# Attention values of two heads in two column groups of one PSUM bank, with the sums of probabilities in separate matmuls

### Which function is being tuned?

```python
# x: 8 x 2048 x 1024; 16 heads of 64 columns, one key and one value head for all
def _L0_attn_ref(x, gamma, Wq, Wkv, Wo):
    ...
    xn = layer_norm(x, gamma)
    q = xn @ Wq
    kv = kv_input @ Wkv
    k, v = jnp.split(kv, 2, axis=-1)
    q = q.reshape(B, S, HEADS, DIM_HEAD).transpose(0, 2, 1, 3) * SCALE
    sim = jnp.einsum('bhid,bjd->bhij', q, k)
    ...
    sim = jnp.where(j_idx > i_idx, neg, sim)
    attn = jax.nn.softmax(sim, axis=-1)
    out = jnp.einsum('bhij,bjd->bhid', attn, v)
    out = out.transpose(0, 2, 1, 3).reshape(B, S, HEADS * DIM_HEAD)
    return out @ Wo
...
    x = x + 0.5 * _L0_ffn_ref(_layernorm(x, axis=-1), L0_ffn_W_fc, L0_ffn_W_proj)
    x = x + _L0_attn_ref(_layernorm(x, axis=-1), L0_attn_gamma, L0_attn_Wq, L0_attn_Wkv, L0_attn_Wo)
    x = x + 0.5 * _L0_ffn_ref(_layernorm(x, axis=-1), L0_ffn_W_fc, L0_ffn_W_proj)
```

### Which lines change?

The weights of an AV matmul are now the 64 columns of values alone. Both heads' products go to one bank, the first head to partitions 0 to 63 and the second to partitions 64 to 127. The sums of probabilities are made by matmuls of their own (SM), with 64 columns of ones as weights, into the other bank in the same two halves. For units off the diagonal VectorE first adds the probabilities of unit u+1 to those of u (PA), and one SM serves both; diagonal units get an SM each. NMA takes one logarithm of 128 partitions instead of two of 64, NMV one multiplication. The slots are built anew: a slot holds the AS of two units, the AV of the two before them, and the SM that is due, with a slot for NMV between.

```diff
--- before.py
+++ after.py
@@ -28,11 +28,8 @@
 NSX = 3
 PIECE = 1024
 PIECES = 4096 // PIECE
-AV_LAG = 2
 FIRST_LEAD = 8
 FIRST_AT = 3
-TOGETHER = 2
-NM_LAG = 2
 
 
 def chunks_of(tb):
@@ -53,39 +50,32 @@
 
 def attention_slots(units):
 
+    groups = [(u, u + 1) for u in units if u % 2 == 0]
     slots = []
-    waiting = []
     scale = []
-    free_from = 0
-    todo = list(units)
-    at = 0
-    next_scores = 0
-    while todo or waiting or scale:
-        at += 1
-        slot = [("NMV", *pair) for pair, since in scale if at - since >= NM_LAG]
-        if slot:
-            free_from = at + 1
-            scale = []
-        if todo and len(waiting) + TOGETHER <= NPT and at >= next_scores:
-            for u in todo[:TOGETHER]:
-                waiting.append((u, at))
-                slot.append(("AS", u))
-            todo = todo[TOGETHER:]
-            next_scores = at + TOGETHER
-        for _ in range(2):
-            if not waiting or scale:
-                break
-            u = waiting[0][0]
-            if at - waiting[0][1] < (AV_LAG + 1 if u in DIAG_NO else AV_LAG):
-                break
-            if UNITS[u][2] == 0 and at < free_from:
-                break
-            waiting.pop(0)
-            slot.append(("AV", u))
-            if UNITS[u][2] == chunks_of(UNITS[u][0]) - 1:
-                slot.append(("NMA", *UNITS[u][:2]))
-                scale.append((UNITS[u][:2], at))
+    added = []
+    for i in range(len(groups) + 1):
+        slots.append([("NMV", *pair) for pair in scale])
+        scale = []
+        slot = []
+        if i < len(groups):
+            slot += [("AS", u) for u in groups[i]]
+        if i:
+            group = groups[i - 1]
+            slot += [("AV", u) for u in group]
+            slot += [("SM", u) for u in added]
+            added = []
+            if group[0] in DIAG_NO:
+                slot += [("SM", u) for u in group]
+            else:
+                slot.append(("PA", group[0]))
+                added = [group[0]]
+            tb, pc, j = UNITS[group[1]]
+            if j == chunks_of(tb) - 1:
+                slot.append(("NMA", tb, pc))
+                scale.append((tb, pc))
         slots.append(slot)
+    slots.append([("NMV", *pair) for pair in scale])
     return slots
 
 
@@ -417,6 +407,15 @@
 Q_NO = numbered("Q", lambda s: s[1:3], lambda s: s[3] == 1)
 WO_NO = numbered("WO")
 NM_NO = numbered("NMA")
+SM_NO = numbered("SM")
+PA_NO = numbered("PA")
+
+
+def sum_of(u):
+
+    return SM_NO[(u if u in DIAG_NO else u - u % 2,)]
+
+
 SX_NO = {k: n - 1 for k, n in numbered("SXL").items()}
 LN_SEQ = list(FIN_NO)
 WB_NO = {}
@@ -657,6 +656,8 @@
         a_ex = sem("a_ex")
         p_mk = sem("p_mk")
         t_av = sem("t_av")
+        v_pa = sem("v_pa")
+        t_sm = sem("t_sm")
         a_nm = sem("a_nm")
         v_nm = sem("v_nm")
         t_wo = sem("t_wo")
@@ -733,7 +734,7 @@
                             E.wait_ge(a_mu, fins)
                             E.wait_ge(v_var, fins)
                         if steps_before(step, "NMV"):
-                            E.wait_ge(v_nm, 2 * steps_before(step, "NMV"))
+                            E.wait_ge(v_nm, steps_before(step, "NMV"))
                     if (ln, tb) in CAST_BY_VECTOR:
                         E.wait_ge(v_cs, CS_V[step[1:]])
                     else:
@@ -857,22 +858,34 @@
                     if j == 0:
                         E.wait_ge(v_vt, tb + 1)
                         if NM_NO[(tb, pc)] > 1:
-                            E.wait_ge(v_nm, 2 * (NM_NO[(tb, pc)] - 1))
+                            E.wait_ge(v_nm, NM_NO[(tb, pc)] - 1)
                         E.wait_ge(a_mu, steps_before(step, "FIN"))
                         E.wait_ge(v_var, steps_before(step, "FIN"))
                     E.wait_ge(a_ex, u + 1)
                     if u in DIAG_NO:
                         E.wait_ge(p_mk, DIAG_NO[u] + 1)
                     last = j == chunks_of(tb) - 1
-                    E.matmul(OA[:, o:512], VA[:, j * 128 + 64:j * 128 + 192], p_t(u, 0, o),
+                    v = VA[:, j * 128 + 64:j * 128 + 128]
+                    E.matmul(OA[0:64, o:512], v, p_t(u, 0, o),
                              start=(j == 0), stop=last, skip_group_check=True)
-                    E.matmul(OB[:, o:512], VA[:, j * 128:j * 128 + 128], p_t(u, 1, o),
+                    E.matmul(OA[64:128, o:512], v, p_t(u, 1, o),
                              start=(j == 0), stop=last, skip_group_check=True).then_inc(t_av, 1)
+                elif kind == "SM":
+                    u = step[1]
+                    tb, pc, j = UNITS[u]
+                    o = first_col(u)
+                    if u not in DIAG_NO:
+                        E.wait_ge(v_pa, PA_NO[(u,)])
+                    last = j == chunks_of(tb) - 1
+                    E.matmul(OB[0:64, o:512], ONE[:, 0:64], p_t(u, 0, o),
+                             start=(j == 0), stop=last, skip_group_check=True)
+                    E.matmul(OB[64:128, o:512], ONE[:, 0:64], p_t(u, 1, o),
+                             start=(j == 0), stop=last, skip_group_check=True).then_inc(t_sm, 1)
                 elif kind == "WO":
                     _, tb, dc = step
                     n = CHUNK_NO[chunk_of(step)]
                     E.wait_ge(*chunk_in(n))
-                    E.wait_ge(v_nm, 2 * NM_NO[(tb, NP - 1)])
+                    E.wait_ge(v_nm, NM_NO[(tb, NP - 1)])
                     E.wait_ge(*free_of(G_BEFORE[("WO", tb, dc)]))
                     bank = g_bank(("WO", tb, dc))
                     for pc in range(NP):
@@ -1024,10 +1037,15 @@
                 elif kind == "NMV":
                     _, tb, pc = step
                     n = NM_NO[(tb, pc)]
-                    E.wait_ge(a_nm, 3 * n)
+                    E.wait_ge(a_nm, 2 * n)
                     E.wait_ge(t_q, Q_NO[(tb, NP - 1)])
-                    E.tensor_mul(ao_t(tb, pc, 0, 64), OA[0:64, :], T2[0:64, :]).then_inc(v_nm, 1)
-                    E.tensor_mul(ao_t(tb, pc, 64, 64), OB[64:128, :], T2[64:128, :]).then_inc(v_nm, 1)
+                    E.wait_ge(t_av, UNIT[(tb, pc, chunks_of(tb) - 1)] + 1)
+                    E.tensor_mul(ao_t(tb, pc), OA[:], T2[:]).then_inc(v_nm, 1)
+                elif kind == "PA":
+                    u = step[1]
+                    E.wait_ge(a_ex, u + 2)
+                    E.wait_ge(t_av, u + 2)
+                    E.tensor_add(p_both(u, 0, 512), p_both(u, 0, 512), p_both(u + 1, 0, 512)).then_inc(v_pa, 1)
                 elif kind == "WO":
                     _, tb, dc = step
                     E.wait_ge(t_wo, WO_NO[(tb, dc)])
@@ -1127,19 +1145,19 @@
                         E.wait_ge(*x_applied(1, 1 if u == 0 else 2, DC - 2))
                         E.wait_ge(*x_applied(1, 1 if u == 0 else 2, DC - 1))
                     if u >= NPT:
+                        E.wait_ge(t_sm, sum_of(u - NPT))
                         E.wait_ge(t_av, u - NPT + 1)
                     E.activation(p_both(u, o, 512 - o), s_both(u, o), AF.Exp,
                                  bias=NCB[:, tb * 8 + pc:tb * 8 + pc + 1]).then_inc(a_ex, 1)
                 elif kind == "NMA":
                     _, tb, pc = step
                     n = NM_NO[(tb, pc)]
-                    E.wait_ge(t_av, UNIT[(tb, pc, chunks_of(tb) - 1)] + 1)
+                    E.wait_ge(t_sm, SM_NO[(UNIT[(tb, pc, chunks_of(tb) - 1)],)])
                     E.wait_ge(v_q, Q_NO[(2 * (tb // 2) + 1, NP - 1)])
                     if n > 1:
-                        E.wait_ge(v_nm, 2 * (n - 1))
-                    E.activation(T2[0:64, :], OA[64:128, :], AF.Ln).then_inc(a_nm, 1)
-                    E.activation(T2[64:128, :], OB[0:64, :], AF.Ln).then_inc(a_nm, 1)
-                    E.wait_ge(a_nm, 3 * n - 1)
+                        E.wait_ge(v_nm, n - 1)
+                    E.activation(T2[:], OB[:], AF.Ln).then_inc(a_nm, 1)
+                    E.wait_ge(a_nm, 2 * n - 1)
                     E.activation(T2[:], T2[:], AF.Exp, scale=-1.0).then_inc(a_nm, 1)
 
         def sync_program(E):
@@ -1150,7 +1168,7 @@
                     if (ln, tb) == (0, 1) and dc == 0:
                         E.wait_ge(*chunk_in(0))
                     if (ln, tb) == (1, 2) and dc == 0:
-                        E.wait_ge(t_av, UNITS_UPTO[2])
+                        E.wait_ge(t_sm, sum_of(UNITS_UPTO[2] - 1))
                     if (ln, tb) in HOME_BEFORE:
                         before = HOME_BEFORE[(ln, tb)]
                         E.wait_ge(*x_applied(*before, dc))
```

### What does the profiler show before the change?

How to read it: one execution, slowest core, us unless ns; L and a number is a source line. 1 busy time by engine, 2 the same in 40 slices (tenths; PEclk the granted TensorE clock), 3 DMA queues, 4 the chain that set the end, 5 groups by cost and what they waited for, 6 DMA issues and landing times.

```text
span 1401.4 us, 20522 instructions; the slowest of 8 cores (1385.9 to 1401.4 us)
## 1 busy us (share of the span) xinstructions
PE 1297.3 (93%) x6168; PEld 546.8 (39%) x6168; DVE 630.1 (45%) x1040; ACT 585.1 (42%) x829; POOL 192.6 (14%) x255
## 2 busy tenths in 40 slices
PE   4999999989888899899889999899999999999997
PEld 1444444433333333344334333333433333344443
DVE  3422477754223245547664323344356211357246
ACT  3333211034366645713132656556455677511300
POOL 0100212122022113113120011010021011110000
PEclk8999999999999999999999999999999999999999
DMA  8796495631641564576634211132444221377463
GB/s 179 131 209 158 80 225 149 143 122 62 111 130 31 143 203 138 164 225 200 201 111 137 78 31 61 60 107 77 135 128 144 76 91 62 128 213 230 151 182 118
DMA packets 96167, 186.51 MB, mean 133 GB/s; under 512 B 5440, under 2 KB 5824, under 8 KB 96064
## 3 DMA queue, kind: packets, MB, share of 16 engines
q1 hardware_dynamic: 83072, 159.67, 36.2%
q0 software_dynamic: 12992, 25.53, 11.6%
HBM read 166.40 MB, written 44.04 MB: 150 GB/s over the span
## 4 chain that ended last, share of the span: by engine, by line
PE 78%; ACT 6%; issue 6%; DVE 5%; DMA 3%; DVEq 1%; SPq 0%; ACTq 0%; POOL 0%; POOLq 0%
PE g L769 28%; PE g L756 26%; PE oa L867 5%; PE sp L849 4%; PE ob L869 4%; PE g L795 4%; PE g L879 3%; ACT PT L1131 3%; PE oa L741 1%; PE ob L743 1%; ACT H L1092 1%; DMA WR<-wp 1%; DMA WR<-wfc 1%; DMA AO<-xin 1%; DVE QS L1005 1%
## 5 line engine op out<-in xcount | busy, mean ns | idle before, releaser
L756 PE MATMUL g<-XN,WR 128*128 128x512 bf16 x2048 | 482.4, 385 | 21.5 <-ACT H L1092 6.3
L769 PE MATMUL g<-H,WR 128*128 128x512 bf16 x2048 | 476.6, 380 | 4.2 <-DMA WR<-wp 2.5
L1131 ACT ACTIVATE PT<-sp,NCB 128x1024 bf16<-128x1024 f32 (+1 forms) x320 | 296.8, 983 | 154.2 <-PE sp L851 154.0
L756 PEld LDWEIGHTS g<-XN,WR 128*128 128x128 bf16 x2048 | 197.7, 99 | 270.9 <-issue 57.5
L769 PEld LDWEIGHTS g<-H,WR 128*128 128x128 bf16 x2048 | 197.0, 98 | 245.2 <-issue 19.3
L941 DVE TENSOR_TENSOR H<-H 128x512 bf16<-128x512 bf16 x256 | 115.2, 452 | 363.9 <-ACT H L1092 360.6
L1092 ACT ACTIVATE H<-g 128x512 bf16<-128x512 f32 x224 | 133.2, 596 | 294.7 <-PE g L756 294.4
L1261 POOL TENSOR_TENSOR PT<-PT,CST 128x256 bf16<-128x256 bf16 x128 | 90.0, 714 | 588.1 <-ACT PT L1131 584.4
L867 PE MATMUL oa<-PT,VA 128*128 128x512 bf16 (+1 forms) x320 | 111.2, 353 | 24.2 <-ACT PT L1131 9.4
L946 DVE TENSOR_TENSOR Y<-g,R 128x512 f32<-128x512 f32 x64 | 44.2, 690 | 157.0 <-PE g L769 156.9
L869 PE MATMUL ob<-PT,VA 128*128 128x512 bf16 (+1 forms) x320 | 109.1, 352 | 0.0
(11 more groups left out here) (91 smaller groups left out, 804.8 us busy)
## 6 DMA issues: line engine op xcount, KB each, us to landing
WR<-wp SPq DMA_DIRECT2D x40, 1024.0 KB, 6.6
WR<-fc SPq DMA_DIRECT2D x28, 1024.0 KB, 6.4
WR<-wfc POOLq DMA_DIRECT2D x12, 1024.0 KB, 12.9
fc<-WR SPq DMA_DIRECT2D x8, 1024.0 KB, 10.6
WR<-wpj POOLq DMA_DIRECT2D x8, 1024.0 KB, 8.9
wp<-WR SPq DMA_DIRECT2D x8, 1024.0 KB, 7.8
x2d<-LNX SPq DMA_DIRECT2D x32, 256.0 KB, 6.0
LNX<-x1d SPq DMA_DIRECT2D x32, 256.0 KB, 6.1
```

What stands on the lines that cost most here:

```text
L756: mm = E.matmul(bank[:], w_tile(n, dc * 512 + (fc % 4) * 128), xn_t(tb, dc), start=(dc == 0), stop=(dc == DC - 1))
L769: mm = E.matmul(bank[:], w_tile(n, fc * 128), h_t(tb, fc), start=(fc == 0), stop=(fc == FCN - 1))
L1131: E.activation(p_both(u, o, 512 - o), s_both(u, o), AF.Exp, bias=NCB[:, tb * 8 + pc:tb * 8 + pc + 1]).then_inc(a_ex, 1)
```

### How long did it take before?

| what | value |
|---|---|
| median of 3 runs | 1402.24 us (1399.12 to 1418.69) |
| the profiled execution: time, span of its slowest core | 1402.91 us, 1401.4 us |
| TensorE (PE) busy | 1297.3 us, 93% |
| VectorE (DVE), ScalarE (ACT), GpSimd (POOL) busy | 45%, 42%, 14% |
| chain that ended last, by engine | PE 78%, ACT 6%, issue 6%, DVE 5%, DMA 3% |
| PE idle before the AV matmul of `oa` (L867) | 24.2 us |
| PE idle before the AS matmul (L849) | 17.7 us |
| attention's units run from | 380 to 1216 us |

### What was predicted before the run?

TensorE was taken to bound the attention stretch. Its work came out about even and some 15 us of new waits were offset by about as much recovered: sum 0 with a small lean to a gain, 1398 us, range 1378 to 1424 us.

### What happened to the run time?

The edit hardly moved the run time (+0.3%).

The changed kernel takes 1404.97 us (median of 20 runs), the kernel before 1400.49 us (20 runs, with those of the table above among them). The ratio, without those executions in which one die ran slower at a lower clock, is 1.003, 95% interval 1.002 to 1.0039: 0.3% slower, small but measured. The profiled execution took 1404.74 us, and its slowest core spans 1403.1 us.

A forecast was written before the change was run, and what follows sets the result against it.

The forecast's parts named there:

- Widths and gaps: TensorE's attention matmuls: 20 us less width, against 6 to 8 us and 13 to 16 us more, about even.
- half-array pairs: Values and sums on TensorE: at 0.23 us per pair of column halves instead of 0.216, 6 to 8 us more.
- additional borders between halves and full matmuls: TensorE: each of 160 groups gains one change from halves to full, 0.08 to 0.1 us each, 13 to 16 us.
- TensorE's work even: Attention stretch: width saved and time lost by pairs and changes to full matmuls come out about even.
- Waits: TensorE's idle time: about 15 us added at pair ends, about as much recovered.
- new waits at half of the pair ends: Next pair's values wait for the scaling behind two more exponentials: 1 us idle at half the ends, about 15 us.
- recovered elsewhere: About 15 us back: values wait less for exponentials, and the old gap of slots at pair ends is gone.
- Sum: 0, with a small lean to a gain: Whole kernel: no change of over 2%, 1398 us forecast; chance 0.74 within 2%, 0.12 faster by over 2%.
- The other side: Column halves not overlapping: 194 us replace 117.5 us, about 1475 us; slower by over 2% had chance 0.14.

### Why was the prediction wrong?

**Widths and gaps: the sum right, one name wrong.** The prediction set 20 us less matmul width against 6 to 8 us for the half-array pairs and 13 to 16 us for additional borders between halves and full matmuls, and called TensorE's work even. Measured were 20.4 us less width of values and sums, and 21.2 us more in short gaps. The additional borders are not the ones that it named: 158 of the 162 lie between the scores, halves by rows, and the values, halves by columns. That such a border costs 0.096 us, as much as one to a full matmul (0.1 us), was luck. The pairs cost less than expected: between two pairs of values it is 0.027 us, about 4 us in all.

**Waits: the balance right.** It took 15 us of new waits at half of the pair ends and about as much recovered elsewhere. Waits before the scores fell by 21.3 us, those before values and sums rose by 17.6 us, others by 1.7 us: 2.0 us less in sum. On the profiled core 23 of the pair ends have a wait of 1.2 to 2.3 us before the values.

**The step that failed: "Sum: 0, with a small lean to a gain".** The time moved the other way, by 0.3%. No term stood behind the lean (1398 us is 4 us under the 1402.24 us of the table), and the sum had no term for TensorE's clock. The kernel before waited in several pieces at a pair end (in one place of its trace 1.22 us, then 0.61, then 0.31 us, with score matmuls between); the changed kernel waits 2.04 us there in one. Long single waits became more: 116 of 2.0 us or more on the eight cores, against 65. About half of them are followed by the lower granted clock (1.2 GHz): after 300 us it stood there 29.7 us on the mean core, before 19.6 us. This costs 4.8 us more, and is larger than the 3.6 us by which the mean core's matmul stretch grew. That the clock follows these waits and not the half-array matmuls is shown by two runs: with the values half a group later, and all halves kept, it was at the lower level for 12.9 us; with only the order of the waits changed, for 17.2 us. With the full matmuls of before in the new slots, where the waits before the values are longest (83.1 us), it was 85.2 us.

**The main cause of the outcome.** The change is two changes, and the second takes back what the first brings. The new matmuls in the old slots took 1395.75 us against 1400.95 us: a gain of 5 us. The new slots with the old matmuls took 1475.19 us: a loss of 74 us, because the next pair's values wait for a scaling that starts behind two exponentials and is longer there. Together they take 1404.97 us. So with the new matmuls the new slots cost 9 us. On the mean core they save 21 us of short gaps and 10 us of waits before the scores, and they add 28 us of waits before the values, 9 us of lower clock and 6 us of other waits, 12 us in sum there. With the old matmuls the scaling in these slots is longer by one logarithm and one multiplication, and 28 pair ends wait 1.4 us longer each than with the new ones. Two edits that shorten the waits at pair ends bring the gain back: with the wait for the scaling put last among TensorE's waits, the kernel took 1391.18 us; with the values half a group later it took 1388.63 us, with 17 us more of gaps. So it is the waits at pair ends, with the clock that falls behind them, that ate the gain, and not the borders.

**The other side.** Column halves that do not overlap were named as the strongest way to a slower kernel, with 1475 us. Both halves of a pair start 0.003 us apart (median of 4601 pairs), so this did not happen. That the slots alone came to the same 1475 us has another cause, told above.

What stays open: VectorE's additions were in every kernel with the new matmuls and were not tested by themselves, and the 1.7 us more of other waits, less than their spread over the cores (47 to 57 us), were not traced to a cause.

### What carries over to other kernels?

When work is merged into fewer, denser places, look at what sits between two uses of a single accumulator: the same idle time in one piece can cost more than in three, because the clock fell behind about half of the single waits of 2.0 to 2.25 us here, and behind one of 96 that came in pieces. Put the wait that is really met last at the end of an instruction's list of waits. Packing a matmul into halves of the array saves width, but each change of kind costs 0.1 us here, between halves by rows and halves by columns as much as to full matmuls. So work of one kind should stand together, unless, as at these pair ends, the distance buys back a longer wait. Test a new order of work apart from the new work: here the old order with the new matmuls was the faster by 9 us.

### What did the runs show of the hardware?

- TensorE's queue takes some 0.106 us for each wait that is already met (so in 88 of 95 cases on core 1; in one place four in a row started at 1166.56, 1166.66, 1166.85 and 1166.96). Three of them behind the one that is met last cost 9.6 us over the kernel, and 6.4 us more by the clock.
- Over the six traces no wait of 1.0 to 1.75 us (643 on all cores after 300 us) was followed by the lower clock; of those from 1.75 to 2.0 us it was 9 of 149, of those from 2.0 to 2.25 us 70 of 149, of the longer ones 228 of 333.
- Between full matmuls and halves by rows or by columns, 0.096 to 0.102 us are lost (medians), in both directions. Between halves by rows and halves by columns it is the same 0.096 us.
- A pair of column halves follows another of the same bank after the width and 0.027 us when the weights are other values, and after the width and 0.002 us from sums to sums.
- VectorE's addition of 128x1024 bf16 took 0.69 us, and its multiplication of 128x512 f32 from PSUM the same 0.69 us.
